# Layer 1's coefficients in PSUM, and the scatter of a pair of lots moved to the next pair

### Which function is being tuned?

```python
def _L1_gnn_ref(h, weight, w_comp, self_loop_weight, A1_w, A1_b, A2_w, A2_b, rel_emb, src, dst, etype):
    x = h[src]
    y = h[dst]
    c = w_comp[etype]
    xb = jnp.einsum('ei,bio->ebo', x, weight)
    msg = jnp.einsum('eb,ebo->eo', c, xb)
    x_hat = x @ A1_w.T + A1_b
    y_hat = y @ A2_w.T + A2_b + rel_emb[etype]
    scale = jnp.sqrt(jnp.asarray(INP_DIM, h.dtype))
    a = jnp.tanh(jax.nn.relu(jnp.sum(x_hat * y_hat, axis=-1) / scale))
    a = jnp.where(a > GAMMA, a, jnp.zeros_like(a))
    nei = jax.ops.segment_sum(a[:, None] * msg, dst, num_segments=N)
    ...
```

### Which lines change?

The coefficients `coef` move from SBUF to PSUM, into bank 6 behind the last of the node sums. VectorE computes a pair's coefficients directly ahead of its products, after the pair's last scatters, rather than between the two reductions of the pair before. TensorE no longer scatters lot by lot: it waits for the second product of the current pair, and then scatters both lots of the pair before; the window offsets are loaded eight at a time, twice for each pair, in place of 32 at once for each turn.

```diff
-        coef = region(LOTS * HB * BASES).rearrange("p (h u b) -> p h u b", h=LOTS, u=HB)
+        coef = ps[:, FEAT:FEAT + LOTS * HB * BASES].rearrange("p (h u b) -> p h u b", h=LOTS, u=HB)
@@ coefficients
                 dve.wait_ge(att_ready[p], i + 1)
+                for k in (2 * p, 2 * p + 1):
+                    dve.wait_ge(mm_done[k], i + 1)
@@ body1 of VectorE
+                    coefficients(i, k // 2)
                     dve.wait_ge(coef_ready[k // 2], i + 2)
                     products(i, k)
                     products(i, k + 1)
...
                     messages(i, k)
-                    if ahead:
-                        coefficients(*ahead)
                     messages(i, k + 1)
 
             score_terms(0, 0, first=True)
             score_sum(0, 0)
-            coefficients(0, 0)
@@ body1 of TensorE
-            def body1(i, end):
-                w = windows(i * BODY, BODY if end else BODY + LOTS * HB)
-                for k in range(LOTS):
-                    if after(i, k, LOTS, end):
-                        edge_terms(*after(i, k, LOTS, end), w[(k + LOTS) * HB:], i * LOTS + (k + LOTS + 1))
+            PAIR = 2 * HB
+
+            def scatter_pair(i, p):
+
+                w = windows(i * BODY + p * PAIR, PAIR)
+                for k in (2 * p, 2 * p + 1):
                     pe.wait_ge(onehot_ready[k], i + 1)
-                    scatter1(i, k, w[k * HB:])
+                    scatter1(i, k, w[k % 2 * HB:])
+
+            def body1(i, first, end):
+                for p in range(LOTS // 2):
+                    if not end:
+                        w = windows((i + 1) * BODY + p * PAIR, PAIR)
+                        edge_terms(i + 1, 2 * p, w, i * LOTS + (2 * p + LOTS + 1))
+                    if p or not first:
+                        pe.wait_ge(row_used[2 * p + 1], i + 2)
+                        scatter_pair(i if p else i - 1, 1 - p)
+                    if not end:
+                        edge_terms(i + 1, 2 * p + 1, w[HB:], i * LOTS + (2 * p + LOTS + 2))
```

More of the change, by code:

```diff
@@ L1393, in _ @@
                 edge_terms(0, k, w[k * HB:], k + 1)
-            with pe.Fori(0, NARROW - 1) as i:
-                body1(i, False)
-            body1(NARROW - 1, True)
+            body1(0, True, False)
+            with pe.Fori(1, NARROW - 1) as i:
+                body1(i, False, False)
+            body1(NARROW - 1, False, True)
+            scatter_pair(NARROW - 1, 1)
             pe.wait_ge(added, 3 * BANKS)
```

### What does the profiler show before the change?

How to read it: one execution, slowest core, us unless ns; L and a number is a source line. 1 busy time by engine, 2 the same in 40 slices (tenths; PEclk the granted TensorE clock), 3 DMA queues, 4 the chain that set the end, 5 groups by cost and what they waited for, 6 DMA issues and landing times.

```text
span 10028.9 us, 104067 instructions
## 1 busy us (share of the span) xinstructions
PE 4339.1 (43%) x23835; PEld 3896.4 (39%) x23836; DVE 4402.7 (44%) x8833; ACT 2226.8 (22%) x5812; POOL 6690.3 (67%) x6577
## 2 busy tenths in 40 slices
PE   3444444445466666666663223222323332232223
PEld 3343443344366666666662222222222222222223
DVE  5444444444377777777773222222223222222222
ACT  1000000000477777777771000000000000000000
POOL 6666666664477887888885666666665666666665
PEclk6555555555655555555555555555555555555556
DMA  3111111111477777777771000000000000000001
GB/s 72 22 22 22 22 22 22 22 22 29 167 220 218 220 219 220 222 219 220 220 221 38 11 12 11 11 11 11 11 11 16 11 11 11 12 11 11 11 11 16
DMA packets 599592, 726.36 MB, mean 72 GB/s; under 512 B 339548, under 2 KB 433308, under 8 KB 596385
## 3 DMA queue, kind: packets, MB, share of 16 engines
q0 software_dynamic: 290064, 544.60, 21.6%
q1 hardware_dynamic: 309497, 181.39, 6.5%
HBM read 685.53 MB, written 40.64 MB: 72 GB/s over the span
## 4 chain that ended last, share of the span: by engine, by line
issue 52%; PE 23%; POOL 16%; another core or an unknown queue 5%; DVE 2%; ACT 1%; DMA 1%; DVEq 0%; SPq 0%; POOLq 0%; ACTq 0%
PE ps L1277 21%; POOL arena L511 15%; POOL lanes L511 1%; PE ps L1280 0%; DVE arena L1005 0%; ACT arena L743 0%; DMA arena<-table,idx 0%; DVE lanes L1142 0%; PE ps L1328 0%; DVE arena L992 0%; PE ps L1359 0%; ACT arena L729 0%; ACT arena L731 0%; PE ps L1358 0%
## 5 line engine op out<-in xcount | busy, mean ns | idle before, releaser
L511 POOL DMA_INDIRECT lanes<-table,idx x4764 | 4500.3, 945 | 2530.0 <-issue 1455.7
L1277 PE MATMUL ps<-arena 128*128 128x128 f32 x9528 | 2383.8, 387 | 4170.5 <-issue 4097.3
L1277 PEld LDWEIGHTS ps<-arena 128*128 128x128 f32 x9528 | 2037.9, 277 | 4454.6 <-issue 4369.9
L511 POOL DMA_INDIRECT arena<-table,idx x1664 | 2072.3, 1245 | 636.6 <-issue 508.6
L987 DVE TENSOR_TENSOR ps<-ps,tabs 128x16 f32<-128x16 f32 x1191 | 210.4, 177 | 4050.6 <-remote 3475.6
L586 ACT COPY idx<-tabs 128x4 int32 (+1 forms) x1191 | 228.1, 193 | 6681.0 <-DMA lanes<-table,idx 6382.8
L1269 PE MATMUL ps<-lanes 128*128 128x32 f32 x3328 | 791.6, 402 | 732.6 <-issue 542.6
L992 DVE TENSOR_TENSOR arena<-ps,node 128x512 f32<-128x512 f32 (+1 forms) x1588 | 1056.5, 682 | 79.9 <-issue 79.4
L1269 PEld LDWEIGHTS ps<-lanes 128*128 128x128 f32 x3328 | 750.3, 330 | 759.9 <-issue 759.9
L1377 PE MATMUL ps<-t,arena 128*128 x3328 | 955.1, 402 | 0.0
L1377 PEld LDWEIGHTS ps<-t,arena 128*128 128x128 f32 x3328 | 859.9, 318 | 0.0
(11 more groups left out here) (201 smaller groups left out, 2776.5 us busy)
## 6 DMA issues: line engine op xcount, KB each, us to landing
arena<-step_rows SPq DMA_DIRECT2D x416, 256.0 KB
lanes<-table,idx POOLq DMA_INDIRECT x4764
arena<-table,idx POOLq DMA_INDIRECT x1664
table<-arena SPq DMA_DIRECT2D x24, 1088.0 KB, 5.0
lanes<-in_edge_attr SPq DMA_DIRECT2D x384, 64.0 KB
table<-h SPq DMA_DIRECT2D x18, 256.0 KB, 2.4
edge_rows<-arena SPq DMA_DIRECT2D x1, 2496.0 KB, 8.4
lanes<-self_loop_table,selfi POOLq DMA_INDIRECT x98
```

Of the source, the lines that this page charges most:

```text
L511: pool.indirect_dma_start(out=into, out_offset=None, in_=tableD[l], in_offset=bass.IndirectOffsetOnAxis(ap=index, axis=0)).then_inc(there, 16)
L1277: last = mm(ps[:, bass.ds(w[u], WB * D)], onehotw[:, k, u, :], wmsg[:, k, u].rearrange("p w f -> p (w f)"), start=False, stop=True, skip_g ...
```

### How long did it take before?

| | before |
|---|---|
| time, median of 3 runs | 10039.7 us |
| the profiled execution's own time | 10030.75 us |
| its span | 10028.9 us |
| busy: PE / DVE / ACT / POOL | 4339.1 / 4402.7 / 2226.8 / 6690.3 us |
| stretch 3700 to 4200 us (inside layer 1), busy: PE / DVE / ACT / POOL | 331.43 / 394.62 / 361.46 / 396.10 us |
| the same stretch: granted TensorE clock, DMA share, GB/s | 0.50, 0.76, 221 |
| scatter of one lot (L1269, at 3823.91 us): 8 passes | 1.91 us |
| reduction of one lot (L1142, at 3821.40 us) | 2.28 us |

### Did it help?

Slower: a run takes 3.4% more time than it did.

The changed kernel takes 10387.23 us (median of 8 runs), the kernel before 10039.84 us beside it (8 runs): a ratio of 1.0344, 95% interval 1.0327 to 1.0361. It is 347 us slower. The profiled execution of the changed kernel has a span of 10368.1 us.

A forecast was written before the change was run, and what follows sets the result against it. Layer 1 was taken as bound by the loop from product through gathers, landing and score: 21.6 us over two pairs, taken as 11.1 us a pair. 208 pairs save 1.4 us each, about 290 us: 9750 us, range 9650 to 9900.

The forecast's parts named there:

- the stretched gathers: Layer 1: a product with both operands in SBUF holds a port against GpSimd, stretching gathers to 2.24 us; one from PSUM doesn't.
- VectorE's products don't get dearer: Layer 1's products on VectorE: reading coefficients from PSUM may cost 0.1 us more each.
- that the stall was a loss and nothing else: Layer 1's gathers: the change removes up to 0.30 us from each of 8, 2.4 us a pair, not all kept.
- the loop of 10.8 to 11.1 us a pair: Layer 1: gathers, landing, terms, reductions, coefficients and product sum to 21.6 us over two pairs, 10.8 each; 11.1 taken.
- the margins of the delayed scatter and of the edge terms: TensorE, layer 1: loads 0.6 and matmuls 3.8 us fit before coefficients 5.5 us later; edge terms and copy have 3 us slack.
- The rival named: Layer 1: scatter, edge terms, copy and score no longer overlap products; 13.5 us a pair, 10,250 us; chance of slower 0.07.

### Why was the prediction wrong?

**The main cause.** With the coefficients in PSUM, VectorE's products no longer stall GpSimd's gathers. The gathers then run one behind the other without a break or a stretch, and TensorE's completion signals (its increments of semaphores, which the trace records) come late as long as they do: 2.83 us behind the modelled end of the matmul in the mean inside a run of gathers, 0.20 us outside one, and most of the late ones only after the run's last gather. Both consumers in the loop hang on those signals, ScalarE's copy of the edge terms (704 us of waiting in 2500 us) and the coefficients (585 us), and the loop from product to product grew from 12.5 to 14.2 us a pair. What shows it is the pair of runs on either side: the placement alone, in the old order, took 10829 us against 10083 us of the kernel before, and the same kernel with useless two-input additions from SBUF after each product, which stall the gathers again, took 10006 us against 10002 us. Those additions also move the products apart and break the runs of gathers, 13.7 in the mean, into runs of 8.0, so they don't tell whether the stretch or the pause is the cure. With every gather's bytes cut to a quarter the placement still cost 4.9%.

**Right: the stretched gathers.** The prediction read from overlaps of gathers with products that a product from SBUF holds GpSimd back and one with a PSUM operand doesn't. The gather of layer 1 went from 1248 to 946 ns with the change; from 2800 to 5200 us 376 of 1531 gathers had taken over 1.2 us before, and none did after. The Trainium skill's page SBUF — State Buffer, section Who interferes with whom, says that a VectorE instruction with two SBUF inputs contends with a GpSimd instruction that reads SBUF; these traces agree, and useless additions with two SBUF inputs stretched the gathers from 948 to 1088 ns.

**Right: VectorE's products don't get dearer.** The sum allowed for 0.1 us more; 2.28 us was measured before and after.

**Wrong: that the stall was a loss and nothing else.** The step that failed is the loop of 10.8 to 11.1 us a pair. It added up gathers, landing, score, reductions and product, and took TensorE's results to be there as soon as its matmuls end. The pair took 14.2 us. In the kernel before, TensorE's signals came late too, 0.92 us in the mean, but most of the late ones came while a product stretched a gather: 140 of the 177 that were over 1 us late were recorded during a gather of over 1.2 us, and such gathers cover 34% of the time. One of them in the timeline of the kernel before:

```profile
3797.78 0.61 PE L1377 MATMUL ps<-t,arena 128*128 x2
...
3802.60 2.28 DVE L1136 TENSOR_TENSOR arena<-arena 128x2048 f32<-128x2048 f32 x1
3803.13 2.57 POOL L511 DMA_INDIRECT arena<-table,idx  x1 [0.30 <-issue]
...
3804.95 0.32 ACT L710 COPY arena<-ps 128x192 f32<-128x192 f32 x1 [4.79 <-remote]
```

The edge terms end at 3798.39 us; their signal is recorded at 3804.93 us, during the stretched gather and just behind the product that ends at 3804.88 us. So the stall that the prediction took away also did something for the loop.

**Wrong: the margins of the delayed scatter and of the edge terms.** The scatters were to be through before the coefficients need them (4.4 us of work against 5.5 us), and the edge terms behind them with ScalarE's copy were to have some 3 us of slack. Both margins were worked out from durations of TensorE and ScalarE. The change's coefficients waited 3.6 us a pair for the scatters of two pairs back, whose last signals were recorded 4.4 us (first pair of a turn) and 3.6 us (second pair) behind the matmuls in the mean. With the new order but the coefficients back in SBUF, where the gathers are stalled much as before (1195 ns), this wait is 0.7 us a pair and the kernel 1.4% slower, so the margin was nearly there by durations, and the late signal used it up.

**The rival named was near.** A pair of 13.5 us, if scatter, edge terms, copy and score no longer overlap the products, with 10,250 us for it, lay within the 0.07 given to any slower outcome. The pair of 14.2 us is near that case in form, and longer. Its trigger was not the order by itself.

**The new order is a cure in part.** In PSUM's bank 6 the coefficients share a bank with the last sums; the Trainium skill's page PSUM — Partial Sum Buffer, section PSUM bank collisions raise a hardware error, says that two engines must not be at the same bank, in the same partitions, at the same time, which no run here tried. The waits that keep them apart also break the gathers into runs of 8.0 instead of 13.7, which fits that the change costs 3.4% where the placement alone costs 7.3%. Without the coefficients' wait the change took 10775 us, against 10083 us before, and had runs of 13.8.

**Where it could have been seen.** The trace of the kernel before has the signs: ScalarE's copy had waited 514.3 us in 2500 us, 456.6 of them for a "remote" release in a program on one core with no other core to wait for, nearly as much as VectorE waited for rows:

```profile
L710 ACT COPY arena<-ps 128x192 f32<-128x192 f32 x401 | 123.8, 309 | 514.3 <-remote 456.6 <-PE ps L1377 55.6 <-issue 1.9
```

The prediction left it out of the sum.

### What carries over to other kernels?

A stall of one engine may be what lets another engine's signals through: before taking it away, look for waits whose end the profile can't ascribe ("remote", "issue" of many us after the producer's last instruction) and ask what runs just then. Where GpSimd issues indirect gathers back to back, don't put a TensorE result with little slack on the loop; break the runs, or consume the result a stage later (the latter was not tried here). And where a change has two parts, one that is meant to gain and one that makes it possible, time each alone: here the part that was meant to gain lost 7.3% by itself, and the part that makes it possible 1.4%.

### What did the runs show of the hardware?

- TensorE's semaphore increments come late while GpSimd issues indirect gathers one behind the other (0.95 us each, 0.30 us apart). With the coefficients moved to PSUM in the old order, increments came 8.60 us late in the mean inside a run of gathers and 0.05 us outside, and in most long waits about 3.2 us after the last gather of the run; in the changed kernel, with runs of 8, most came 1.8 us after it. Some come in the middle of a run (46 of 172 and 55 of 335 of those over 1 us late). Those of ScalarE and VectorE came 0.01 us behind their instructions before and after the change. By what path they are held stays open, and since matmul ends are modelled, so does whether the matmul's own end is held with them.
- Gathers that a VectorE product stretches let them through more often: before the change, 140 of 177 late increments were recorded during a stretched gather, in 34% of the time.
- It isn't mainly bandwidth: with a quarter of the bytes in each row, DMA share 0.30, they were still 5.13 us late inside runs. As many rows were fetched, so GpSimd's issuing and the DMA engines' work on many rows are not told apart.
- Added work made a kernel faster: two additions of 1.22 us in each pair took the kernel with the coefficients in PSUM, old order, from a ratio of 1.0729 to 1.0005, though VectorE was then busy for 0.96 of the time.
- The Trainium skill's page SBUF — State Buffer, section Who interferes with whom, says that TensorE and ScalarE never wait on anyone at their SBUF ports. No run here tests the ports; what came late here is TensorE's signal.
